# Which engine issues the transfers of the maxima: ScalarE instead of GpSimd

## The diff under test

The function `fill_max_rows` and its two calls leave GpSimd's program. The same wait and the same two DMAs now stand in ScalarE's `copy_max_t`, directly behind the copy that they read, and so ahead of the exponential that follows it in ScalarE's program. The semaphores and their counts stay.

```diff
-            def fill_max_rows(b):
-                pool.wait_ge(s_c_t_sb, b + 1)
-                t = slice(b % 2 * P, b % 2 * P + P)
-                for g in range(2):
-                    row, part = 64 * g + QROWS, PARTS * GROUP * g
-                    pool.dma_start(stack[row:row + PARTS, b // 2 % STACK_RING, 0, :, t],
-                                 max_t[part:part + PARTS * GROUP, b % 2, :]).then_inc(s_c_row[b % 2], 16)
...
-                if batch_exists(2 * j + 1):
-                    fill_max_rows(2 * j + 1)
...
-                if batch_exists(2 * j + 2):
-                    fill_max_rows(2 * j + 2)
...
                 act_e.activation(max_t[:, b % 2, :], in_bank[0:PARTS * H, 0:P // 2].bitcast(BF16), ACT.Copy)\
                     .then_inc(s_c_t_sb, 1)
+                act_e.wait_ge(s_c_t_sb, b + 1)
+                t = slice(b % 2 * P, b % 2 * P + P)
+                for g in range(2):
+                    row, part = 64 * g + QROWS, PARTS * GROUP * g
+                    act_e.dma_start(stack[row:row + PARTS, b // 2 % STACK_RING, 0, :, t],
+                                    max_t[part:part + PARTS * GROUP, b % 2, :]).then_inc(s_c_row[b % 2], 16)
```

## The program it belongs to

```python
x = x + tanh(g_xattn) * attention(layernorm(x), ctx, ctx, mask)
x = x + tanh(g_ffn) * experts(layernorm(x))      # 8 routed, top 2, and a shared one

# in attention:
scores = einsum('bhqd,bhkd->bhqk', q, k) / sqrt(8)
scores = where(mask == 0, -1e9, scores)
attn = softmax(scores, axis=-1)                  # needs the maximum of each row
out = einsum('bhqk,bhkd->bhqd', attn, v)
```

## The kernel as it stood

| what | value |
|---|---|
| time, median of 3 runs | 243.8 us (243.42 to 247.05) |
| profiled execution | 244.59 us, span 242.8 us |
| TensorE (PE) busy | 216.0 us, 89% |
| VectorE (DVE) busy | 170.2 us, 70% |
| ScalarE (ACT) busy | 166.8 us, 69% |
| GpSimd (POOL) busy | 153.8 us, 63%, of it 19.6 us in the 32 issues from `max_t` |
| `max_t` into `stack`, issue to landing | median 2.4 us, 6 KB each |

### Its profile

The page is one execution under the profiler, slowest core; times in us unless marked ns, Lnnn a source line. Parts: engine busy times, 40 slices in busy tenths (PEclk is TensorE's granted clock), DMA queues, the critical chain, the costliest instruction groups (busy, mean ns, idle before and its releaser), DMA issues.

```text
span 242.8 us, 5820 instructions
## 1 busy us (share of the span) xinstructions
PE 216.0 (89%) x2043; PEld 153.1 (63%) x2043; DVE 170.2 (70%) x382; ACT 166.8 (69%) x320; POOL 153.8 (63%) x207
## 2 busy tenths in 40 slices
PE   1596798897999989989999999898999999999994
PEld 0253255564676765656676888666778888888862
DVE  3665667878789678894599855599746676567663
ACT  2211247674677775669698779986878878988891
POOL 6767464758698675749449785564657556765640
PEclk9998879999999999999999999999999999999998
DMA  6537775868556555120824332042382544243301
GB/s 211 176 113 203 211 213 154 243 185 238 162 154 168 158 140 162 34 55 8 152 68 132 112 108 91 11 123 89 132 156 62 132 159 127 64 120 127 106 1 43
DMA packets 28709, 30.97 MB, mean 128 GB/s; under 512 B 4392, under 2 KB 21032, under 8 KB 28680
## 3 DMA queue, kind: packets, MB, share of 16 engines
q1 hardware_dynamic: 26896, 29.60, 43.5%
q10 hardware_dynamic: 760, 0.79, 1.1%
q0 software_dynamic: 1024, 0.21, 0.5%
HBM read 25.07 MB, written 4.26 MB: 121 GB/s over the span
## 4 chain that ended last, share of the span: by engine, by line
PE 53%; DVE 14%; DMA 10%; issue 10%; POOL 7%; ACT 2%; ACTq 2%; SPq 1%; DVEq 0%; POOLq 0%
POOL hid_lo L583 5%; DMA stack<-max_t 4%; DVE neg_max L870 4%; PE bank L1352 4%; PE bank L1358 4%; PE bank L1353 4%; PE bank L1185 3%; DMA parts_scratch<-qk_parts 3%; PE score_banks L1125 3%; PE score_banks L1149 3%; PE bank L1274 2%; PE score_banks L1272 2%; PE bank L1272 2%; PE bank L1273 2%; PE score_banks L1274 2%
## 5 line engine op out<-in xcount | busy, mean ns | idle before, releaser
L583 POOL TENSOR_TENSOR hid_lo<-xin,hid_hi 128x512 fp32r<-128x512 f32 x49 | 63.8, 1303 | 39.3 <-ACT hid_hi L782 38.2
L870 DVE TENSOR_REDUCE neg_max<-score_banks 128x8 f32<-128x1024 f32 x32 | 39.0, 1220 | 17.0 <-PE score_banks L1149 16.9
L639 ACT ACTIVATE probs<-prob_banks 128x1024 f32<-128x1024 f32 x32 | 32.4, 1014 | 13.0 <-PE prob_banks L1162 13.0
L526 POOL DMA_DIRECT2D stack<-max_t x32 | 19.6, 614 | 21.5 <-ACT max_t L632 20.9
L782 ACT ACTIVATE hid_hi<-xin 128x512 fp32r<-128x512 f32 x52 | 32.4, 624 | 0.3
L1352 PE MATMUL bank<-hid_hi,we_hi 128*128 128x512 f32 x52 | 21.5, 413 | 0.1
L976 DVE SCALAR_TENSOR_TENSOR stack<-score_banks,ecols_sb,stack 128x512 f32<-128x512 f32 (+1 forms) x18 | 13.5, 747 | 11.4 <-PE score_banks L1274 6.1
L976 DVE SCALAR_TENSOR_TENSOR stack<-prob_banks,ecols_sb,stack 128x512 f32<-128x512 f32 (+1 forms) x17 | 12.7, 748 | 12.0 <-PE prob_banks L1274 7.8
L1358 PE MATMUL bank<-hid_lo,we_hi 128*128 128x512 f32 x52 | 20.7, 399 | 0.0
L1353 PE MATMUL bank<-hid_hi,we_lo 128*128 128x512 f32 x52 | 20.5, 395 | 0.0
L976 DVE SCALAR_TENSOR_TENSOR stack<-bank,ecols_sb,stack 128x512 f32<-128x512 f32 (+1 forms) x17 | 12.7, 748 | 9.4 <-PE bank L1274 5.3
(11 more groups left out here) (166 smaller groups left out, 603.3 us busy)
## 6 DMA issues: line engine op xcount, KB each, us to landing
weight_rows<-routing_scratch SPq DMA_DIRECT2D x16, 256.0 KB, 3.3
parts_scratch<-qk_parts SPq DMA_DIRECT2D x7, 384.0 KB, 3.6
stack<-parts_scratch SPq DMA_DIRECT2D x14, 192.0 KB
we_in<-experts SPq DMA_DIRECT2D x7, 312.0 KB, 4.6
xin<-xc SPq DMA_DIRECT2D x8, 256.0 KB, 4.2
mask_in<-mk SPq DMA_DIRECT2D x8, 256.0 KB, 3.1
stack<-parts_scratch SPq DMA_DIRECT2D x14, 128.0 KB
weight_rows<-routing_scratch SPq DMA_DIRECT2D x8, 224.0 KB, 3.0
```

The source lines that it names most:

```text
L583: pool.tensor_tensor(hid_lo[:, n % HID_RING], hid_of(n), hid_hi[:, n % HID_RING], ALU.subtract).then_inc(s_hid_lo, 1)
L639: act_e.activation(probs[:, n % PROB_RING], prob_banks[:, :, :], ACT.Exp, scale=QSCALE)\
L870: dve.tensor_reduce(neg_max[:, b % 2, :, 0, G * h:G * h + G], score_banks[:, :, :].rearrange("p g (h k) -> p g h k", h=G), AX.X, ALU.max, ...
```

## Measured

The kernel now needs 8.1% more time.

The kernel after the change takes 264.1 us (263.82 to 264.36) beside 243.9 us before (four runs of each): a ratio of 1.081, with a 95% interval of 1.076 to 1.085. The forecast was 249.8 us with a range up to 255.0. Ratios are made without the few slow runs, which lie over 1.5% above the fastest of their kernel; the medians and the ranges in brackets include them.

The account below looks back on a forecast made before the run. The prediction took TensorE's order in the attention steps, gated by ScalarE's exponentials, as the bound. Stalls of +6.6 us less 0.6 us in early pairs gave +6.0 on 243.8, so 249.8 us, range 244.8 to 255.0.

Parts of the forecast that it names:

- What bounds the attention steps: Attention steps: TensorE's order of work bounds, a pair in about 11 us; ScalarE's exponentials gate its mask adds, then VectorE's maximum.
- The slack: Between an exponential's end and TensorE's mask add: 0.74 us in a pair's first half, 0.51 us in the second.
- The delay of one exponential: On ScalarE behind the copy of the maxima: 0.1 us wait plus two issues at 0.55 us, put at about 1.3 us.
- VectorE's queue was to absorb 0.25 us of it: Stalls of about 0.55 and 0.8 us a pair, cut to 1.1 us by a little slack in VectorE's queue.
- Six of the eight pairs were to feel it: Six of eight attention pairs stall, together +6.6 us; in the early pairs TensorE's wait for the rows hides the delay.
- 0.6 us to be won back: Early pairs, where TensorE waits for the rows: the earlier issue gives back some 0.3 us twice, -0.6 us.
- The way out that was named (ScalarE's queue landing the rows sooner): Rows land some 2 us sooner in two loaded stretches, slack absorbs the issues: about 241 us; no chance of its own given.

## Afterwards

### Why the prediction was wrong

**The cause.** The change made the kernel 8.1% slower because ScalarE has to issue two DMAs between the copy of the maxima and the exponential. It works through its program in order, so the exponential starts 1.7 us later (1.87 us behind the start of the copy, before 0.18), and TensorE can't put the next mask into the probability banks until that exponential has read them. TensorE waits 17.8 us for exponentials in the kernel after, and its matmuls had no such wait in the list before, while the span grew by 19.6 us. Runs on the chip show it: with the issues left on GpSimd and a needless computation of 1.59 us in their place on ScalarE, the kernel took 262.9 us; with all issues on ScalarE but behind the exponential, 244.1 us, as before the change. A third one, with one of the two issues ahead of the exponential and the other left on GpSimd, took 252.9 us. With the issues on GpSimd and ScalarE only made to wait for its own copy, it took 245.1 us, a ratio of 1.000 (0.997 to 1.004).

**What bounds the attention steps: right.** The forecast had TensorE's order of work as the bound, the exponential as what gates its next mask add, and VectorE's maximum behind that. After the change TensorE's matmuls wait 17.8 us for exponentials, and VectorE's maximum waits 31.8 us for scores where it waited 16.9.

**The slack: nearly right.** It had said that an exponential can come 0.74 us late in the first half of a pair and 0.51 us in the second before TensorE stalls. With a delay of 1.69 us the mask adds came 0.95 and 1.27 us late, so the slack was 0.74 and 0.42 us.

**The delay of one exponential: mis-sized, and the largest miss.** The forecast took 0.55 us for an issue, 0.1 us for the wait, and 1.3 us for the whole delay, though its own terms add up to 1.2. An issue took 0.72 us (717 to 792 ns, 32 of them), and the delay was 1.69 us: 1.47 us for the two issues, 0.12 us for the wait for the copy, which a run with that wait alone showed, and about 0.1 us between the last issue and the exponential. ScalarE's own issues before had taken 0.48 us for a plain tile and 0.82 us on average in a run of six with several dimensions (0.68 us in the median, with one of 1.37); the transfers of the maxima, which fold 24 partitions into 3, came out beside that median. Because the slack is subtracted first, 0.4 us more of delay on 1.3 made a stall of 2.2 us a pair where 1.35 had been worked out. Over eight pairs, 2.2 us each is 17.8 us of the 20 lost; the forecast had 1.1 us in six pairs, 6.6 us. On the window itself the Trainium skill, in Perfetto Trace Analysis, section "DMA Instruction — HWDGE (DVE, Sync)", says that the recorded time of such an issue runs from its semaphores being met through the descriptor generation until the sequencer is free for its next instruction. The trace agrees: the exponential starts 0.11 us after the recorded end of the issues (89.56 to 89.67).

**VectorE's queue was to absorb 0.25 us of it: it absorbed nothing.** A pair became 2.2 us longer (13.6 against 11.4 us), which is the sum of the two late mask adds, 0.95 + 1.27. When TensorE's scores came late, VectorE's maximum waited for them: 1.60 us for the first scores behind the delayed exponential of the pair between 87.80 and 101.43 us, where it had waited 0.41 us before.

**Six of the eight pairs were to feel it: nearly all did.** The early steps were held to be hidden behind the waits for the rows, with 0.6 us to be won back. Those waits (2.9 us in two places) did vanish. The earlier issue isn't needed for that: with the issues left on GpSimd and ScalarE held by a computation instead, they also shrank to 0.2 us. But the exponentials' delay came on the same path, and those steps grew as well. From the copy of the second batch's maxima at 31.88 to that of the last batch's at 128.91 there are seven steps of one pair. They took 97.0 us, where before (31.57 to 110.78) they took 79.2 us. All of the growth of the span but 1.8 us lies in them. Step by step it was 3.5, 2.1, 1.7, 2.3, 2.3, 2.4 and 3.6 us; the waits for the rows had stood in the second (0.9 us) and the third (2.0 us).

**The clock was left out.** The forecast had no term for it. TensorE's granted clock was at the lower level of 1.2 GHz in stretches where it had not been there before, for instance near 73 us (0.55 of full speed from 72 to 74 us) and near 127 us (0.50 from 126 to 128 us). Ahead of both TensorE had stood waiting for exponentials: its matmuls were busy for 0.71 us in the 2 us ahead of 70 us, and for 1.11 us in the 2 us ahead of 125 us. A stretch that was there before grew as well, from about 33 to 36 us before to about 33 to 39 us after. The two steps that grew most, by 3.5 and 3.6 us, hold such stretches; those at full clock grew by 2.1 to 2.4 us. The step with the stretch near 73 us grew by only 1.7 us, as it also lost a wait of 2.0 us for the rows. TensorE's busy time rose by 5.3 us in all, 216.0 to 221.3. An estimate of the most that the clock can have cost: the clock not granted was 3.4% of 262.4 us after (8.9 us) and 1.8% of 242.8 us before (4.4 us), so about 4.5 us of the 19.6. With it the terms come close to the measured growth: 17.8 us of stalls and 4.5 us of clock, less the 2.9 us of waits for the rows that vanished, are 19.4 us. That the added idle time brought the lower clock isn't shown by a run of its own.

**The way out that was named (ScalarE's queue landing the rows sooner) didn't matter.** The run with the issues behind the exponential keeps that queue and measures 1.000 of the time before (0.996 to 1.004), though TensorE waited only 0.9 us for these rows there and not 2.9. Neither does the queue cost anything measurable. The Trainium skill, in DMA: Bandwidth & Descriptors, section "Issuing engines are not separate DMA queues", says that starting DMAs on several engines at once only saves the time that the sequencer takes to start one, "which is usually small relative to the DMA itself". The runs agree in so far as the other queue alone gained nothing. The size beside the DMA isn't the right measure for this case: 0.72 us is small beside a landing of 2.4 us, and yet two of them in the wrong place, 16 times over, made 8%.

### What to carry to other kernels

Before a DMA issue is moved to a computing engine, look at the instruction that follows it in that engine's program and at who waits for it: the cost is the issue's time, less that follower's slack, each time. Put the issue behind the instruction that others wait for; the same 32 issues cost 20 us ahead of the exponential and nothing measurable behind it. For the time of an issue take a row of an issue with the same shape of access, and when the slack is about half the delay, carry the error of the delay into the range: it comes through undiminished.

### What the runs showed of the hardware

- ScalarE's queue issues DMAs while its engine computes. With the issues behind the exponential they ran from 88.30 to 89.77, beside an exponential from 88.17 to 89.17. Thus 1.47 us of issues pushed back only what stood behind them. The same 1.47 us ahead of the exponential ran beside nothing on that engine: the copy had ended (at 88.07, the issues from 88.09), and the exponential stood behind them.
- The time of an issue doesn't follow the bytes: on ScalarE it was 0.72 us for 6 KB that fold 24 partitions into 3, 0.48 us for 128-partition tiles of 2.5 KB and of 64 KB alike, 0.45 us for 256 KB, and 0.27 to 0.32 us for 16 KB from 8 partitions to DRAM. That it follows the shape fits these rows, but no run changed the shape alone. GpSimd's time for the 6 KB issue was less, 0.58 us in the median.
- A profile can hide such a cost twice: the engine's busy time leaves issues out (166.8 and 167.5 us, with 23 us more of work on its queue), and the idle time ahead of the exponential was put down to a matmul that had ended 0.9 us earlier.
